# Low parts of three one-hot tables on GpSimd instead of VectorE, in a recommendation tower

## The edit

GpSimd makes the low parts of tables 7, 9 and 10 (counted from 0) behind its 25th, 30th and 34th gather, straight from `hi` in SBUF, with a semaphore of its own; ScalarE leaves out their copies into PSUM. All that waited for a low part waits for the right one of two semaphores.

```diff
+    LOW_BEHIND_GATHER = {7: 25, 9: 30, 10: 34}
+    by_vector = [i for i in range(NS) if i not in LOW_BEHIND_GATHER]
...
+        def wait_low(engine, i):
+            if i in LOW_BEHIND_GATHER:
+                engine.wait_ge(pool_lo_ready, list(LOW_BEHIND_GATHER).index(i) + 1)
+            else:
+                engine.wait_ge(lo_ready, by_vector.index(i) + 1)
...
                 if i >= RAW:
-                    sp.wait_ge(lo_ready, i - RAW + 1)
+                    wait_low(sp, i - RAW)
...
+            def low_part(i):
+                pool.wait_ge(hi_ready, i + 1)
+                if slot_free(i, LOW):
+                    pool.wait_ge(chunk_done, slot_free(i, LOW))
+                nc.gpsimd.tensor_tensor(lo[:, i % LOW, :], raw[:, i % RAW, :], hi[:, i % HIGH, :].bitcast(F32), ALU.subtract
+                                        ).then_inc(pool_lo_ready, 1)
...
                         ).then_inc(rows_in[t * NG + g], 16)
+                        gathers += 1
+                        for i in LOW_BEHIND_GATHER:
+                            if LOW_BEHIND_GATHER[i] == gathers:
+                                low_part(i)
...
                 for i in ahead[:1]:
                     high_part(i)
-                    copy_high_part(i)
+                    if i in by_vector:
+                        copy_high_part(i)
...
                 for i in ahead[1:]:
-                    copy_high_part(i)
+                    if i in by_vector:
+                        copy_high_part(i)
...
-            low_part(7)
             for u in range(3, NU):
...
                 for i in ahead[:1]:
-                    low_part(i)
+                    if i in by_vector:
+                        low_part(i)
                 for c in range(half, unit_chunks[u]):
                     one_hot_chunk(u, c)
                 for i in ahead[1:]:
-                    low_part(i)
+                    if i in by_vector:
+                        low_part(i)
...
-                                pe.wait_ge(lo_ready, i + 1)
+                                wait_low(pe, i)
```

More of the change, by code:

```diff
@@ L200, in dlrm_tower @@
         lo_ready = sem("lo_ready")
+        pool_lo_ready = sem("pool_lo_ready")
         onehot_ready = sem("onehot_ready")
@@ L297, in _ @@
                                ).then_inc(row_id_made, 1)
+            def low_part(i):
[4 more added lines that the diff above has]
+                                        ).then_inc(pool_lo_ready, 1)
             pool.wait_ge(index_in, 16)
+            gathers = 0
             for t in range(NT):
@@ L326, in copy_high_part @@
                 act.wait_ge(hi_ready, i + 1)
-                act.wait_ge(lo_ready, i)
+                act.wait_ge(lo_ready, by_vector.index(i))
                 nc.scalar.activation(hi_ps[:], hi[:, i % HIGH, :].bitcast(F32), ACT.Copy).then_inc(hi_copied, 1)
@@ L465, in low_part @@
                 else:
-                    dve.wait_ge(hi_copied, i)
+                    dve.wait_ge(hi_copied, by_vector.index(i))
                     high = hi_ps[:]
```

## The program it belongs to

```
e = stack([tbl_n[ids[:, n]] for n in range(26)], axis=1)   # 512 x 26 x 128
T = concat([r_dense[:, None, :], e], axis=1)               # 512 x 27 x 128
Z = einsum('bnd,bmd->bnm', T, T)                           # Gram matrix of each sample
z = Z[:, iu0, iu1]                                         # upper triangle, 351 values
h = concat([z, r_dense], axis=1)
h = maximum(h @ W_top1 + b_top1, 0)                        # 479 -> 512
h = maximum(h @ W_top2 + b_top2, 0)                        # 512 -> 256
y = h @ W_top3                                             # 256 -> 1
```

## The kernel as it stood

| what | value |
|---|---|
| median of 3 runs | 140.4 us (139.95 to 140.81) |
| the profiled execution's own time | 140.81 us |
| its span | 139.0 us |
| TensorE matmul, busy | 108.6 us (78%) |
| GpSimd, busy | 61.3 us (44%), of it 60 gathers 60.4 us, 1,007 ns each |
| VectorE, busy | 59.2 us (43%); 11 low parts of 1,210 ns each |
| ScalarE, busy | 47.8 us (34%); 10 copies of a high part of 1,029 ns each |
| instruction queues (q8, q14) | 12 packets, 0.20 MB; 3 packets, 0.02 MB |
| chain that ended last | TensorE 59%, "issue" 19%, VectorE 15%, ScalarE 3% |

### Its profile

The page is one execution under the profiler, slowest core; times in us unless marked ns, Lnnn a source line. Parts: engine busy times, 40 slices in busy tenths (PEclk is TensorE's granted clock), DMA queues, the critical chain, the costliest instruction groups (busy, mean ns, idle before and its releaser), DMA issues.

```text
span 139.0 us, 3429 instructions
## 1 busy us (share of the span) xinstructions
PE 108.6 (78%) x1508; PEld 83.9 (60%) x1508; DVE 59.2 (43%) x107; ACT 47.8 (34%) x77; POOL 61.3 (44%) x68
## 2 busy tenths in 40 slices
PE   6979989850491479999999320499999899979794
PEld 2358848620361136688887111396999779968692
DVE  1896998720920007999960000006053044120630
ACT  4338499600701018946143200003135106222302
POOL 4878778778777517856787778000000000000000
PEclk9999999998568556999999975557999999999999
DMA  3978799982481102741111111000000000000000
GB/s 104 367 232 291 284 252 363 312 277 73 66 286 57 52 5 60 263 117 36 45 54 52 42 57 57 19 5 7 5 5 5 0 5 5 0 5 5 0 5 1
DMA packets 6471, 13.46 MB, mean 97 GB/s; under 512 B 1944, under 2 KB 2840, under 8 KB 6456
## 3 DMA queue, kind: packets, MB, share of 16 engines
q1 hardware_dynamic: 4536, 9.30, 20.2%
q0 software_dynamic: 1920, 3.94, 10.1%
HBM read 13.23 MB, written 0.00 MB: 95 GB/s over the span
## 4 chain that ended last, share of the span: by engine, by line
PE 59%; issue 19%; DVE 15%; ACT 3%; DMA 2%; SPq 0%; DVEq 0%; ACTq 0%
PE wide_ps L581 23%; PE wide_ps L629 10%; DVE onehot L456 10%; PE wide_ps L661 9%; PE bank_ps L674 6%; PE bank_ps L613 5%; DVE lo L473 4%; PE wide_ps L655 3%; DMA ids_bc<-ids_small 2%; ACT bank_ps L328 1%; PE bank_ps L640 1%; PE bank_ps L683 1%; PE bank_ps L561 1%; ACT T L348 1%; DVE z L528 0%
## 5 line engine op out<-in xcount | busy, mean ns | idle before, releaser
L305 POOL DMA_INDIRECT rows<-tbl,index x60 | 60.4, 1007 | 24.7 <-issue 17.1
L581 PE MATMUL wide_ps<-onehot,hi 128*128 128x512 f32 x88 | 28.8, 419 | 8.7 <-issue 7.9
L456 DVE TENSOR_SCALAR onehot<-ids_bc,row_id 128x1024 fp32r<-128x1024 int16 (+1 forms) x50 | 32.9, 718 | 3.3 <-DMA ids_bc<-ids_small 2.2
L581 PE MATMUL wide_ps<-onehot,lo 128*128 128x512 f32 x88 | 29.2, 418 | 4.2 <-issue 3.9
L581 PEld LDWEIGHTS wide_ps<-onehot,hi 128*128 128x128 f32 x88 | 16.2, 195 | 14.8 <-issue 10.1
L629 PE MATMUL wide_ps<-T 128*27 128x27 f32 x1024 | 15.0, 199 | 11.5 <-issue 10.7
L348 ACT ACTIVATE T<-bank_ps 128x512 f32<-128x512 f32 (+1 forms) x16 | 8.9, 575 | 42.9 <-PE bank_ps L613 29.5
L581 PEld LDWEIGHTS wide_ps<-onehot,lo 128*128 128x128 f32 x88 | 17.4, 200 | 9.2 <-issue 5.2
L629 PEld LDWEIGHTS wide_ps<-T 128*27 128x27 f32 x1024 | 12.2, 112 | 15.0 <-issue 12.4
L473 DVE TENSOR_TENSOR lo<-raw,bank_ps 128x1024 fp32r<-128x1024 f32 x10 | 12.1, 1210 | 20.6 <-ACT bank_ps L328 15.0
L528 DVE STREAM_TRANSPOSE z<-wide_ps 128x416 f32<-128x416 f32 x4 | 2.4, 610 | 28.6 <-PE wide_ps L629 28.6
(11 more groups left out here) (34 smaller groups left out, 50.7 us busy)
## 6 DMA issues: line engine op xcount, KB each, us to landing
raw<-tbl SPq DMA_DIRECT2D x11, 512.0 KB, 3.7
ids_bc<-ids_small SPq DMA_DIRECT2D x5, 256.0 KB, 2.8
rows<-tbl,index POOLq DMA_INDIRECT x60
w1z<-W SPq DMA_DIRECT2D x3, 234.0 KB
w<-W SPq DMA_DIRECT2D x2, 256.0 KB
dense_sb<-dense_t SPq DMA_DIRECT2D x1, 256.0 KB
raw_more<-tbl SPq DMA_DIRECT2D x2, 128.0 KB
w1d<-W SPq DMA_DIRECT2D x1, 256.0 KB
```

The lines of the kernel that those rows point to most:

```text
L305: nc.gpsimd.indirect_dma_start(out=rows[:, t % 2, s, :], out_offset=None, in_=tables[n], in_offset=bass.IndirectOffsetOnAxis(ap=index[:, t ...
L456: nc.vector.tensor_scalar(onehot[:, q % CHUNK_RING, 0:b - a, :], ids_bc[:, a:b, :], row_id[:, kind(u), c:c + 1], None, ALU.is_equal).then_ ...
L581: return nc.tensor.matmul(wide_ps[:, 2 * (u % 2) + k, :], part, onehot[:, (first_chunk[u] + c) % CHUNK_RING, k, :], start=start, stop=stop)
```

## Forecast, written ahead of the run

The prediction took the end of the gathers to bound the kernel: release near 100 instead of 89.3, against perhaps 3.7 us of work run earlier, net about +6.5 us, giving 147 us, range 136 to 152.

## Measured

The edit cost 3.1% of the run time.

| what | before | after |
|---|---|---|
| median (range), 12 runs each | 141.99 us (139.95 to 145.26) | 149.42 us (143.94 to 153.75) |
| ratio, with its 95% interval | | 1.0313 (1.0229 to 1.0397) |
| the profiled execution and its span | 140.81 us, 139.0 us | 143.94 us, 142.1 us |

The change makes the kernel about 3% slower. The ratio compares only the fast runs of each kernel, six of 12 before and three of 12 after, which is why it is smaller than that of the two medians, 149.42 / 141.99 = 1.052.

What follows compares the result with a forecast made beforehand.

Steps and rivals of the forecast that it cites:

- The gathers set the end: First Gram block: TensorE runs freely only from 89.27, 2.4 us after the last gather, so the gathers' end sets the kernel's end.
- Why the gathers hold TensorE up: Stalls of TensorE, GpSimd and ScalarE without awaited data, read as late instruction blocks that come only when gathers pause.
- The price of a subtraction on GpSimd: Three subtractions enter the gather stream at 2.4 us each, an estimate of twice VectorE's 1.21 us.
- The wait for the tenth table's high part: GpSimd's tenth-table subtraction waits for ScalarE's high part, perhaps at 54, ending 56.5; last gather 98, release near 100.
- The credit of 3.7 us for Gram work done early: Instructions arriving in the long pause let perhaps 3.7 us of Gram and first-layer work run earlier.
- The other side: Gram stall independent of gathers; only the shorter third pair counts, kernel near 137 us; faster by over 1% given 0.3.

## Afterwards

### Why the prediction was right in its direction and too high by half

The main cause: the first Gram block doesn't run freely before the gathers are over, and the change puts 7.46 us of subtractions into the stream of gathers. In the traces compared the last gather ends at 89.44 us instead of 86.82 and TensorE runs freely (its release) from 93.31 instead of 89.27; behind that both kernels take about 49 us. What the change gains ahead of it, a Gram block that starts 11.64 us earlier, is spent in a crawl, one to five matmuls at a time with idle time between them.

- **The gathers set the end: right.** The prediction read it mainly from one coincidence, TensorE let go 2.4 us behind the last gather. Taken out, moved and delayed, the gathers took the release with them. Without the last 15 gathers the changed kernel took 123.74 us and was released 1.89 us behind the 45th. With those 15 held back until the first Gram block was through, that block was let go early and the second one crawled instead, until 2.9 us behind the 60th gather. In a second trace of the changed kernel the last gather ended 7.08 us later and the release came 7.21 us later. Over eight such releases the lag was 1.6 to 4.0 us. The prediction carried a fixed 2.4; the 1.42 us by which the lag grew is a third of the 4.04 us, and what sets the lag stays open.
- **Why the gathers hold TensorE up: not shown.** The prediction took it for late instruction blocks that come only when gathers pause. The Trainium skill ("Runtime: NRT & Kernel Launch", section "Instruction fetch mechanics") says that instructions come in 16 KiB blocks by a DMA queue of the sequencer's own; the 12 packets of 16 KB in these traces agree. It calls the cost of crossing a block "mostly hidden"; the rows here do not show otherwise. For no such packet moved during the 13.0 us crawl of before nor from 66.55 to 93.31 in the changed kernel, and the next one came 1.5 and 1.2 us behind the release. So no packet's arrival ended the crawl. Nor did one let ScalarE go at 51.45 before: the second instruction queue moved its first packet of the span at 53.8. Nor are gathers enough by themselves: beside them TensorE was busy 19.41 of the 19.60 us before the changed kernel's Gram block, with 94 matmuls and 92 weight loads. What it waits for in the crawl, all of it put down to "issue", stays open.
- **The price of a subtraction on GpSimd: right.** Estimated at 2.4 us, measured 2.38, 2.68 and 2.40, about twice VectorE's 1.21. The Trainium skill ("GPSIMD Engine Reference", section "3.1 Elementwise — side-by-side cycle accounting") has a measured ratio of 1.96 for a `tensor_tensor` add of 2,048 fp32 elements; the median of the subtractions of 1,024 here, 2.40 / 1.21 = 1.98, agrees.
- **The wait for the tenth table's high part: wrong, and the largest miss.** The prediction let GpSimd stand until ScalarE made that part at 54 us, and so had the last gather end at 98 and the release at 100. The part started at 44.62, and the subtraction at 45.76 without a wait. The prediction had kept most of the stall that held ScalarE until 51.45 before; in the changed kernel ScalarE took its groups at 38.68, 2.2 us after the 25th gather's end at 36.50, while the first subtraction ran. With a pause of 2.2 us there and no work moved, ScalarE was let go at 38.94 and took the third pair of tables at 48.60 instead of 55.27. Whether the pause did that, and how much of the gain belongs to the work taken off VectorE and ScalarE, isn't settled. In the second trace of the changed kernel, of 151.99 us, the last gather did end near the forecast, at 96.52, but by other waits: 6.64 us for the eighth table's high part and only 1.64 for the tenth's.
- **GpSimd's own waits: left out of the sum.** Its waits of 3.93 and 1.95 us of before shrink to 0.30 each. So 7.46 us of subtractions moved the last gather by only about 2.2 us.
- **The credit of 3.7 us for Gram work done early: too high.** TensorE had 81 Gram matmuls through before its release where it had 61 before, and the span behind the release shrank by 0.9 us. Long pauses were to let that work run earlier; the last of the three subtractions ended at 56.2 us, before the Gram block started at 64.67, and it crawled all the same.
- **The sum.** Forecast 147 us, 6.6 us over the 140.4 of before; its own terms, a release 10.7 us later less 3.7, give 7.0. Measured was a ratio of 1.0313, about 4.4 us, and 1.019 when measured once more. Release 10.7 us later was forecast, 4.04 was measured. The last gather was put some 8.5 us too late and the credit 2.8 us too large; the two pull in opposite ways, so it is partly luck that the forecast came no further off.
- **The other side, that the Gram stall does not follow the gathers and only the shorter third pair of tables counts, near 137 us: not so.** The stall followed them in every trace that had one. With fewer gathers the sign of the change turned: cut to 45 of them, the changed kernel took 123.74 us and the kernel before 130.65, one run each.

### What to carry to other kernels

Where idle time is put down to "issue" and ends shortly behind the last of a long run of gathers, suspect that the end of the gathers is a deadline, and test it by leaving some of them out. Work put between them then costs there what it doesn't take from GpSimd's own waits: here 2.24 us for 7.46 us of work. Before moving work to an idle engine, ask what that engine's end lets go, and whether its idle time lies between the transfers or behind them. A gain ahead of such a deadline can be lost whole: here 11.64 us came to 0.9 us of shorter work behind it. And look into the DMA queues before naming the cause of "issue": here they took the support from the first reading, late instruction blocks.

### What was not expected

- More idle time in one place came from less in another: the Gram block started 11.64 us earlier and crawled 15.7 us longer. Near its end the crawl gave one matmul per 0.7, 1.4 or 2.1 us; over it the mean granted clock was 0.55 of full speed (64.6 to 93.3 us), where it was 0.71 in the shorter crawl of before.
- With the same three subtractions the gathers of the changed kernel ended at 89.44 us in one trace and at 96.52 in another. In the second GpSimd stood 6.64 us before the first subtraction for a high part that ScalarE made at 40.74 instead of 34.99; ScalarE itself had stood idle 9.88 us just before, for a reason the trace does not name. A gather behind a wait for another engine takes that engine's delays along; before the change no gather waited directly for one of ScalarE's high parts.
